# A decoder layer on one core: six moves in the first batch and in the passage to the expert part

## The chip, the cores and the metric

The kernel runs on one core of a Trainium2 chip. The time is device microseconds (us) of that core. Five engines work beside each other: TensorE (PE in the profile), VectorE (DVE), ScalarE (ACT), GpSimd (POOL) and SyncE (SP), which here issues every transfer. An engine runs its own instructions in the order in which they are written; between engines only semaphores order the work.

## The reference

The input is x of 16 batches, 256 tokens and 512 features, and a context of the same shape. In short:

```python
h = x * rsqrt(mean(x*x) + 1e-6) * norm_w
q, k, v = heads(h @ Wq.T), heads(h @ Wk.T), heads(h @ Wv.T)      # 8 heads of 64, rope on q and k
beta, ig, og = sigmoid(h @ Wbeta.T + bbeta), ...                 # three gates per token and head
M_t = beta_t * M_(t-1) + ig_t * scale * k_t v_t^T ;  y_t = (q_t M_t) * og_t
x = layernorm(x + y @ Wout.T + bout)
r_t = 0.9 * r_(t-1) + ctx_t * ctx_t ;  x = layernorm(x + x * r_t)
xn = layernorm(x) * gamma + beta ;  x = layernorm(x + x + gelu(xn @ w1[e] + b1[e]) @ w2[e] + b2[e])
```

The last line has 8 experts, each for a fixed eighth of the tokens of each of four parts, with 2048 hidden features; gelu is the exact one. All is float32.

## The kernel before

Every product is made three times to keep float32 precision (`exact_product`, lines 82 to 86): high by high, high by low, low by high. So each operand is split in a high part, which ScalarE copies, and a low part, which GpSimd or VectorE subtracts.

The first half of the run has 16 batches. `body(b)` of each engine does a part of batch b (projections, rope, gates, decay scans), a part of batch b-1 (scores, weighted values, output projection, memory of the context) and a part of batch b-2 (the second norm). Inside, eight slots `n` mix them; the order is written out by hand. The eight scans of a batch (L929, one for each head) turn the forget gates, spread over all partitions in `f_all`, into the table `decays`; `weigh` (L963) multiplies two heads' scores by it. Batch 0 has an order of its own: after slot 3 it has done two scans, the other six come at the end of the body together with the low parts of the output weights (L892).

The second half runs the experts: `up` into `v_ps` and `gate_ps`, gelu there by ScalarE (L684), split by VectorE (L1090, L1092), `down` into four banks. The weights come in slabs of 1 MB, `w1_raw` and `w2_raw`, two buffers each, which lie over tiles of the first half. The passage is `body(15)` and `body(16)`, where the last two batches run beside the first expert's tokens (statistics, `expert_normalize` L679, `turn_tokens` L1341, `token_high` L666, `token_low` L1079), its first slabs and its first two `up` blocks.

Places that the text speaks of:

- `rope_parts(b, j)` (L952 to L954) writes rotated q and k of token block j; `rotate(b, j)` on GpSimd adds them (L769) and applies the output gate (L773); `turn_qk` (L1218) transposes; `keep_qkT` (L559) copies.
- `residual(b)` (L781) adds the bias to x. The next load of x (L341) waits for it.
- `gate(b)` (L552) is the sigmoid. In the kernel before it waits from batch 1 on for all scans of the batch before, because the spread of the gates (`spread_f`, L372, L375, L376) overwrites `f_all`.
- `sum_gates` (L897, L903) multiplies the gates' sums by the rms row, which goes through HBM (`store_rms` L361, `spread_rms` L367).
- `grow_memory` (L581) puts the context's memory into `c_both`; `add_memory` (L997) multiplies it into `res`; `norm_stats` (L986, L990) follows.

Of the kernel before, what the change touches and what calls it, by code (L numbers as in the profile page):

```python
# [95 lines left out]
def layer_program(nc, scope, x, xT, ctx_in, norm_w, wT, wgT, bg, woutT, bout, gamma, beta, w1, b1, w2, b2,  # L96
# [189 lines left out]
    w1_raw = [later("w1_raw0", home["f_all"], dt=F32), later("w1_raw1", home["rot"], dt=F32)]  # L286
    w2_raw = [later("w2_raw0", home["xT_raw"], dt=F32), later("w2_raw1", home["rot"] + half, dt=F32)]
# [46 lines left out]
    with nc.Block() as block:  # L334

        @block.sync
        def _(sp):
# [31 lines left out]
            def spread_f(b):  # L369

                sp.wait_ge(gates_done, b.after(1, 1))
                sp.dma_start(f_dram[b.odd].rearrange("(h t) -> h t", h=NH), gates[0:NH, :]).then_inc(f_stored, 16)  # L372
                sp.wait_ge(f_stored, b.after(16, 16))
                rows = f_dram[b.odd].rearrange("(h t) -> h t", h=NH)
                sp.dma_start(f_all[:, :, P:DW], rows.partition_broadcast(P)).then_inc(f_in, 16)  # L375
                sp.dma_start(f_all[:, :, 0:P], rows[:, P:L].partition_broadcast(P)).then_inc(f_in, 16)  # L376
# [11 lines left out]
            spread_f(Step(0))  # L388
            sp.dma_start(gamma_sb[:], gamma).then_inc(e_const_in, 16)
# [3 lines left out]
            def body(b):  # L393
                if (b + 1).within(B):
                    store_rms(b + 1)
                    spread_rms(b + 1)
# [67 lines left out]
            sp.wait_ge(f_stored, last.after(16, 16))  # L464
            load_w2(ahead, 0)
            sp.wait_ge(decay_done, last.after(NH, NH))
            load_w1(ahead, 0)
# [19 lines left out]
        def _(act):  # L487
# [58 lines left out]
            def gate(b):  # L546
                act.wait_ge(gates_summed, b.after(1, 1))
                if b.n >= 1:
                    act.wait_ge(f_stored, (b - 1).after(16, 16))
                    act.wait_ge(decay_done, (b - 1).after(NH, NH))  # L550
                    act.wait_ge(gates_turned, (b - 1).after(1, 1))
                act.activation(gates[:], gates_sum[:], ACT.Sigmoid, bias=gate_bias[:]).then_inc(gates_done, 1)  # L552
# [38 lines left out]
            def body(b):  # L591
# [9 lines left out]
                for c in range(KC):  # L601
# [10 lines left out]
                    if b.n == B and c == 0:  # L612
                        split_w2(Step(0), 0)
# [15 lines left out]
                if b.n == B - 1:  # L629
                    act.wait_ge(e_const_in, 16 * 3)  # L630
                    token_high(Step(0), 0)
                    token_high(Step(0), 1)
                    split_w1(Step(0), 0)
                    token_high(Step(0), 2)
                    token_high(Step(0), 3)
                    keep_qkT(b, 1)
                if (b - 1).within(B):
                    grow_memory(b - 1)
                if b.n == B - 1:
                    square_ctx(b)  # L640

# [66 lines left out]
        def _(pool):  # L708
# [74 lines left out]
            def body(b):  # L783
# [12 lines left out]
                if b.n == B:  # L796
                    split_w2(Step(0), 0)
                if b.within(B):
                    rotate(b, 0)
                if b.n == B - 1:  # L800
                    expert_scale(Step(0), 0)
                if b.within(B):
                    rotate(b, 1)
                if b.n == 0:
                    residual(b)
                elif (b + 1).within(B) and b.n >= 1:
                    residual(b + 1)
                if b.n == B - 1:
                    first_w1_low()

# [65 lines left out]
        def _(dve):  # L876
# [123 lines left out]
            def body(b):  # L1000
# [3 lines left out]
                for n in range(NH):  # L1004
# [13 lines left out]
                    if b.n == B and n == 5:  # L1018
                        split_hidden(Step(0), 0)
                    if b.n == B - 1 and n == 1:  # L1020
                        expert_stats(Step(0), 0)
                    if b.n == 0 and n == 0:
                        dve.wait_ge(w_lo, W_OF[1])
                    if b.within(B) and n == 3:
                        rope_parts(b, 0)
                        if b.n == 0:
                            gate_v(b, 1)
                            rope_parts(b, 1)
                        clear_f(b)
                    if b.within(B):  # L1030
                        for m in SCANS.get(n, ()):
                            if b.n != 0 or m < 2:
                                scan(b, m)
                    if b.within(B) and n == 6 and b.n != 0:
                        gate_v(b, 1)
# [26 lines left out]


# [400 lines left out]
```

## Time and profile before

| what | value |
|---|---|
| time, median of 3 runs (lowest, highest) | 1331.86 us (1327.94, 1332.89) |
| the profiled execution: its own time, its span | 1327.37 us, 1325.4 us |
| PE busy | 1292.0 us, 97% |
| DVE busy | 749.4 us, 57% |
| ACT busy | 505.4 us, 38% |
| POOL busy | 688.5 us, 52% |
| granted TensorE clock, mean | 0.993 |

The 40 slices of the page are 33.1 us each. TensorE's digit is 7 in the first of them and 9 nearly everywhere else; the clock digit is below 9 only in the second slice (33 to 66 us). Up to about 570 us the run is in its 16 batches, from about 600 us in its experts. A share of 97% says that a gain can only lie where TensorE waits or runs at a lower granted clock.

### The profile page before, as it was taken

The numbers are of one execution on the slowest core, as the hardware profiler recorded it, in microseconds if no ns is written. First come the engines' busy times: TensorE is split into PE (matmuls) and PEld (weight loads), VectorE is DVE, ScalarE is ACT, GpSimd is POOL, SyncE is SP. The second block draws the span as 40 slices with busy tenths as digits, with TensorE's granted clock in tenths as the row PEclk, the third lists the DMA queues.
The fourth block names the chain that finished last, engine by engine and source line by source line (L and its number), as shares of the span: only waits on it lengthen the run. The fifth ranks groups of instructions, "written<-read, shape, count | busy, mean of one in ns | idle before, by whom it ended". The sixth has DMA issues, their size and how long they took to land.

```text
span 1325.4 us, 17902 instructions
## 1 busy us (share of the span) xinstructions
PE 1292.0 (97%) x6334; PEld 1012.3 (76%) x6334; DVE 749.4 (57%) x1256; ACT 505.4 (38%) x723; POOL 688.5 (52%) x405
## 2 busy tenths in 40 slices
PE   7799999999999999989999999999999999999998
PEld 6467777777777777758888888888888888888886
DVE  5678888888888888863333343343243423432424
ACT  5233333333333333363343433534443435334330
POOL 3745444555454555446528437647374284375561
PEclk9889999999999999999999999999999999999999
DMA  7333333332333332432515407116135063071220
GB/s 258 97 97 113 113 112 112 102 94 94 111 112 112 112 112 82 143 112 88 191 40 174 152 0 262 64 37 225 64 116 207 1 212 112 0 262 64 73 87 32
DMA packets 107196, 150.67 MB, mean 114 GB/s; under 512 B 8744, under 2 KB 50704, under 8 KB 107152
## 3 DMA queue, kind: packets, MB, share of 16 engines
q1 hardware_dynamic: 107152, 150.08, 33.2%
q8 instruction: 28, 0.46, 0.1%
q14 instruction: 16, 0.13, 0.0%
HBM read 133.14 MB, written 16.92 MB: 113 GB/s over the span
## 4 chain that ended last, share of the span: by engine, by line
PE 55%; DVE 1%; ACT 1%; issue 1%; DMA 0%; POOL 0%; POOLq 0%; DVEq 0%
PE qk_ps L86 4%; PE qk_ps L85 4%; PE qk_ps L84 4%; PE v_ps L86 4%; PE v_ps L84 4%; PE gate_ps L86 4%; PE gate_ps L84 4%; PE gate_ps L85 4%; PE v_ps L85 4%; PE s_ps L84 2%; PE s_ps L86 2%; PE s_ps L85 2%; PE y_ps L84 2%; PE y_ps L86 2%; PE y_ps L85 2%; PE turn L1341 1%
## 5 line engine op out<-in xcount | busy, mean ns | idle before, releaser
L769 POOL TENSOR_TENSOR rot<-rot 128x1024 f32<-128x1024 f32 x32 | 88.3, 2760 | 184.9 <-DVE rot L954 184.9
L850 POOL TENSOR_TENSOR w_lo<-w_raw,w_hi 128x2048 fp32r<-128x2048 f32 x31 | 143.4, 4627 | 72.8 <-ACT w_hi L651 72.8
L842 POOL TENSOR_TENSOR w_lo<-w_raw,w_hi 128x2048 fp32r<-128x2048 f32 x32 | 147.8, 4619 | 11.7 <-ACT w_hi L661 11.7
L929 DVE TENSOR_TENSOR_SCAN decays<-f_all,diag 128x384 f32<-128x384 f32 x128 | 148.5, 1211 | 0.6
L1090 DVE CAST hid_hi<-gate_ps 128x512 fp32r<-128x512 f32 x62 | 42.9, 692 | 185.0 <-ACT gate_ps L684 184.8
L1090 DVE CAST hid_hi<-v_ps 128x512 fp32r<-128x512 f32 x62 | 42.9, 692 | 179.9 <-ACT v_ps L684 179.9
L684 ACT ACTIVATE gate_ps<-gate_ps,b_cols 128x512 f32<-128x512 f32 x64 | 42.2, 659 | 188.3 <-PE gate_ps L86 188.3
L814 POOL TENSOR_TENSOR rstd_b<-mean_var_b,ln_eps_b 128x4 f32<-128x4 f32 x15 | 3.0, 201 | 211.3 <-DVE mean_var_b L1075 211.3
L84 PE MATMUL qk_ps<-wqkv_hi,xT_parts 128*128 128x512 f32 x256 | 108.9, 425 | 1.9 <-DVE wqkv_lo L888 1.1
L86 PE MATMUL qk_ps<-wqkv_hi,xT_parts 128*128 128x512 f32 x256 | 102.3, 399 | 0.0
L84 PE MATMUL v_ps<-xnT_hi,w_hi 128*128 128x512 f32 x256 | 102.2, 399 | 0.0
L84 PE MATMUL gate_ps<-xnT_hi,w_hi 128*128 128x512 f32 x256 | 102.0, 399 | 0.0
L85 PE MATMUL qk_ps<-wqkv_lo,xT_parts 128*128 128x512 f32 x256 | 101.7, 397 | 0.0
L86 PE MATMUL v_ps<-xnT_hi,w_lo 128*128 128x512 f32 x256 | 100.8, 394 | 0.0
L86 PE MATMUL gate_ps<-xnT_hi,w_lo 128*128 128x512 f32 x256 | 100.7, 393 | 0.0
L85 PE MATMUL gate_ps<-xnT_lo,w_hi 128*128 128x512 f32 x256 | 100.5, 393 | 0.0
L85 PE MATMUL v_ps<-xnT_lo,w_hi 128*128 128x512 f32 x256 | 100.4, 392 | 0.0
L684 ACT ACTIVATE v_ps<-v_ps,b_cols 128x512 f32<-128x512 f32 x64 | 42.3, 662 | 151.8 <-PE v_ps L86 151.7
L86 PE MATMUL qk_ps<-w_hi,hid_lo 128*128 128x512 f32 x248 | 97.7, 394 | 0.0
L85 PE MATMUL qk_ps<-w_lo,hid_hi 128*128 128x512 f32 x248 | 97.5, 393 | 0.0
L84 PE MATMUL qk_ps<-w_hi,hid_hi 128*128 128x512 f32 x248 | 97.4, 393 | 0.0
L963 DVE TENSOR_TENSOR probs<-turn,decays 128x384 f32<-128x384 f32 x128 | 64.4, 544 | 40.6 <-PE turn L1232 40.6
(206 smaller groups left out, 3152.6 us busy)
## 6 DMA issues: line engine op xcount, KB each, us to landing
w_raw<-in_w SPq DMA_DIRECT2D x64, 1024.0 KB, 7.4
f_all<-f_dram SPq DMA_DIRECT2D x16, 1024.0 KB, 4.9
xT_raw<-in_xT SPq DMA_DIRECT2D x16, 512.0 KB, 5.8
x_both<-in_x SPq DMA_DIRECT2D x16, 512.0 KB, 4.8
f_all<-f_dram SPq DMA_DIRECT2D x16, 512.0 KB, 6.0
c_both<-in_ctx_in SPq DMA_DIRECT2D x16, 512.0 KB, 6.5
x_dram<-res SPq DMA_DIRECT2D x16, 512.0 KB, 7.2
x_both<-x_dram SPq DMA_DIRECT2D x8, 1024.0 KB, 5.2
```

What stands on the lines that cost most here:

```text
L84: eng.matmul(out, lhs_hi, rhs_hi, start=first, stop=False)
L85: eng.matmul(out, lhs_hi, rhs_lo, start=False, stop=False)
L86: return eng.matmul(out, lhs_lo, rhs_hi, start=False, stop=last)
L684: act.activation(up_ps[c % 2][:], up_ps[c % 2][:], ACT.Gelu, bias=b1_cols[:, bass.ds(e.after(FC, c), 1)]).then_inc(gelu_done, 1)
L769: pool.tensor_tensor(a, a, rot_b[j], ALU.add).then_inc(rot_done, 1)
L814: pool.tensor_tensor(e_rstd[n][:], e_mean_var[n][:, :, 1], e_ln_eps[:], ALU.add).then_inc(e_var_eps[n], 1)
L842: pool.tensor_tensor(w2_lo[s % 2][:], w2_raw[s % 2][:], w2_hi[s % 2][:].bitcast(F32), ALU.subtract)\
L850: pool.tensor_tensor(w1_lo[s % 2][:], w1_raw[s % 2][:], w1_hi[s % 2][:].bitcast(F32), ALU.subtract)\
L929: dve.tensor_tensor_scan(decays[:, n, :], f_all[:, n, :], diag[:], 0.0, ALU.mult, ALU.add).then_inc(decay_done, 1)
L963: dve.tensor_tensor(probs[:, n % 4, :], score_banks(b)[n % 2][:, 0:DW], decays[:, n, :], ALU.mult).then_inc(probs_done, 1)
L1090: dve.tensor_copy(high, up_ps[c % 2][:]).then_inc(hid_hi_done, 1)
L1341: mm = pe.transpose(turn[k % 2][:, m * P:(m + 1) * P], xn[:, m, k * P:(k + 1) * P], ident[:])
```

## The change

Six edits, in five engines' programs.

1. Buffers of the first slabs: `w1_raw0` goes over `xT_raw` (and the gates' tiles behind it), `w2_raw0` over `f_all`. SyncE now loads w1's slab first and w2's slab after the last scan.
2. ScalarE makes the high part of w1's slab ahead of all four `token_high`, and the high part of w2's slab straight after the last `keep_qkT` of `body(15)`, ahead of `grow_memory(14)`; before it stood in `body(16)`, behind `scale_x2(14)`. GpSimd makes w2's low part at the end of `body(15)`; before it did so in `body(16)` behind `norm_scale` and `context_low`.
3. A gelu of one column is put at the end of ScalarE's `body(15)`.
4. The first expert's token statistics come in parts: three `bn_stats` in slot 1, one in slot 2, the aggregation in slot 4. The first hidden block is split in slot 7, not 5.
5. Batch 0: the forget gates are cleared and the first two scans run ahead of `rope_parts(0, 1)`; GpSimd does `residual(0)` between its two `rotate`; `store_rms(1)` is issued ahead of three small loads.
6. `gate(1)` no longer waits for the scans of batch 0; in its place SyncE waits for them between the store of batch 1's gates and their spread into `f_all`.

```diff
-    w1_raw = [later("w1_raw0", home["f_all"], dt=F32), later("w1_raw1", home["rot"], dt=F32)]
-    w2_raw = [later("w2_raw0", home["xT_raw"], dt=F32), later("w2_raw1", home["rot"] + half, dt=F32)]
+    w1_raw = [later("w1_raw0", home["xT_raw"], dt=F32), later("w1_raw1", home["rot"], dt=F32)]
+    w2_raw = [later("w2_raw0", home["f_all"], dt=F32), later("w2_raw1", home["rot"] + half, dt=F32)]
...
                 sp.wait_ge(f_stored, b.after(16, 16))
+                if b.n == 1:
+                    sp.wait_ge(decay_done, NH)
...
             spread_f(Step(0))
+            store_rms(Step(1))
             sp.dma_start(gamma_sb[:], gamma).then_inc(e_const_in, 16)
...
                 if (b + 1).within(B):
-                    store_rms(b + 1)
+                    if b.n >= 1:
+                        store_rms(b + 1)
...
+            load_w1(ahead, 0)
+            sp.wait_ge(decay_done, last.after(NH, NH))
             load_w2(ahead, 0)
-            sp.wait_ge(decay_done, last.after(NH, NH))
-            load_w1(ahead, 0)
...
-                    act.wait_ge(decay_done, (b - 1).after(NH, NH))
+                    if b.n >= 2:
+                        act.wait_ge(decay_done, (b - 1).after(NH, NH))
...
-                    if b.n == B and c == 0:
-                        split_w2(Step(0), 0)
...
                 if b.n == B - 1:
+                    split_w1(Step(0), 0)
                     act.wait_ge(e_const_in, 16 * 3)
-                    token_high(Step(0), 0)
-                    token_high(Step(0), 1)
-                    split_w1(Step(0), 0)
-                    token_high(Step(0), 2)
-                    token_high(Step(0), 3)
+                    for k in range(KC):
+                        token_high(Step(0), k)
                     keep_qkT(b, 1)
+                    split_w2(Step(0), 0)
                 if (b - 1).within(B):
                     grow_memory(b - 1)
                 if b.n == B - 1:
                     square_ctx(b)
+                    act.activation(warm[:], one[:], ACT.Gelu)
...
-                if b.n == B:
-                    split_w2(Step(0), 0)
                 if b.within(B):
                     rotate(b, 0)
                 if b.n == B - 1:
                     expert_scale(Step(0), 0)
+                if b.n == 0:
+                    residual(b)
                 if b.within(B):
                     rotate(b, 1)
-                if b.n == 0:
-                    residual(b)
...
                 if b.n == B - 1:
                     first_w1_low()
+                    split_w2(Step(0), 0)
...
-                    if b.n == B and n == 5:
+                    if b.n == B and n == 7:
                         split_hidden(Step(0), 0)
                     if b.n == B - 1 and n == 1:
-                        expert_stats(Step(0), 0)
+                        token_stats(range(0, NM - 1))
+                    if b.n == B - 1 and n == 2:
+                        token_stats(range(NM - 1, NM))
+                    if b.n == B - 1 and n == 4:
+                        token_means()
...
                         if b.n == 0:
                             gate_v(b, 1)
-                            rope_parts(b, 1)
                         clear_f(b)
...
+                    if b.n == 0 and n == 3:
+                        rope_parts(b, 1)
...
+            def token_stats(ms):
+                dve.wait_ge(x2_in, 16)
+                for m in ms:
+                    dve.bn_stats(e_stats[0][:, m, :], x2[:, m, :]).then_inc(e_stats_done[0], 1)
+
+            def token_means():
+                dve.wait_ge(e_stats_done[0], NM)
+                dve.memset(moment[:], 0.0)
+                for m in range(NM):
+                    dve.bn_aggr(e_mean_var[0][:, m, :], e_stats[0][:, m, :]).then_inc(e_mean_done[0], 1)
```

## Rows read from the trace of the kernel before

**Rows 1.** Waits of TensorE, whole span: us in total, times, longest.

```profile
PE turn L1230 <- ACT qkT L559: 6.1, 2, 5.4
PE turn L1230 <- DVE probs L963: 4.2, 1, 4.2
PE s_ps L1245 <- DVE probs L963: 2.7, 1, 2.7
...
PE turn L1218 <- POOL rot L773: 2.1, 1, 2.1
PE v_ps L84 <- DVE v L936: 1.7, 1, 1.7
```

**Rows 2.** Busy time and granted clock (PEclk) by stretch, behind two waits.

```profile
46.70:51.10 4.40, 4.40 (x14) 2.75 (x14) 1.57 (x3) 0.00 (x0) 2.78 (x1) 0.50 0.11 13
...
69.45:75.20 5.75, 5.75 (x22) 3.85 (x23) 5.75 (x10) 0.38 (x1) 0.00 (x0) 0.50 0.63 199
```

**Rows 3.** Timeline of VectorE, first batches: start, us of all, [idle before].

```profile
32.21 1.22 DVE L952 TENSOR_TENSOR rot<-qk_ps,rope_x 128x1024 f32<-128x1024 f32 x1 [4.90 <-PE qk_ps L86]
...
34.69 3.96 DVE L929 TENSOR_TENSOR_SCAN decays<-f_all,diag 128x384 f32<-128x384 f32 x2
...
38.98 0.77 DVE L903 TENSOR_TENSOR gates_sum<-gates_sum,rms_rows 24x256 f32<-24x256 f32 x1
39.68 5.18 DVE L929 TENSOR_TENSOR_SCAN decays<-f_all,diag 128x384 f32<-128x384 f32 x6
44.79 2.46 DVE L892 TENSOR_TENSOR wout_lo<-wout_raw,wout_hi 128x512 fp32r<-128x512 f32 x4
...
63.91 4.57 DVE L929 TENSOR_TENSOR_SCAN decays<-f_all,diag 128x384 f32<-128x384 f32 x2
```

**Rows 4.** Timeline of GpSimd, first batches.

```profile
28.80 1.04 POOL L773 TENSOR_TENSOR rot<-rot,o_tok 128x512 f32<-128x512 f32 x1
34.71 3.12 POOL L769 TENSOR_TENSOR rot<-rot 128x1024 f32<-128x1024 f32 x1 [4.86 <-DVE rot L954]
...
39.44 10.04 POOL L781 TENSOR_TENSOR xb_both<-x_both,bout_all 128x1024 f32<-128x1024 f32 x1
```

**Rows 5.** Timeline of ScalarE, first batches.

```profile
45.03 0.51 ACT L552 ACTIVATE gates<-gates_sum,gate_bias 24x256 f32<-24x256 f32 x1 [10.64 <-DVE decays L929]
```

**Rows 6.** Timeline of SyncE's queue, first batches.

```profile
49.50 0.38 SPq L341 DMA_DIRECT2D x_both<-in_x  x1
...
57.09 0.37 SPq L375 DMA_DIRECT2D f_all<-f_dram  x1
```

**Rows 7.** DMA issues between 20 and 45 us: KB each, us to landing.

```profile
f_all<-f_dram SPq DMA_DIRECT2D x1, 512.0 KB, 7.0
```

**Rows 8.** Timeline of VectorE in the passage.

```profile
539.13 2.25 DVE L997 SCALAR_TENSOR_TENSOR res<-res,mean_var,c_both 128x512 f32<-128x512 f32 x2
...
547.72 2.47 DVE L1071 BATCH_NORM_STATS2 stats_b<-x_both 128x6 f32<-128x512 f32 x4 [3.33 <-DMA x_both<-x_dram]
...
581.17 1.41 DVE L997 SCALAR_TENSOR_TENSOR res<-res,mean_var,c_both 128x512 f32<-128x512 f32 x2
```

**Rows 9.** Timeline of GpSimd in the passage.

```profile
537.76 2.41 POOL L781 TENSOR_TENSOR xb_both<-x_both,bout_all 128x1024 f32<-128x1024 f32 x1 [0.43 <-DVE res L975]
...
574.69 4.53 POOL L837 TENSOR_TENSOR w_lo<-w_raw,w_hi 128x2048 fp32r<-128x2048 f32 x1 [0.91 <-ACT w_hi L651]
```

**Rows 10.** Timeline of ScalarE in the passage.

```profile
579.12 1.44 ACT L581 ACTIVATE c_both<-qk_ps,one,memory_raw 128x512 f32<-128x512 f32 x2
...
587.63 1.90 ACT L661 ACTIVATE w_hi<-w_raw 128x2048 fp32r<-128x2048 f32 x1
...
589.81 1.28 ACT L684 ACT_TABLE_LOAD   x1
```

**Rows 11.** Timeline of TensorE in the passage.

```profile
579.27 0.49 PE L1230 MATMUL turn<-qkT 64*128 64x128 f32 x4 [0.69 <-ACT qkT L559]
...
594.29 1.12 PE L1245 MATMUL s_ps<-probs,v 128*64 128x256 f32 x4 [2.73 <-DVE probs L963]
```

More of the change, by code:

```diff
@@ L801, in body @@
                     expert_scale(Step(0), 0)
+                if b.n == 0:
+                    residual(b)
                 if b.within(B):
                     rotate(b, 1)
-                if b.n == 0:
-                    residual(b)
-                elif (b + 1).within(B) and b.n >= 1:
+                if (b + 1).within(B) and b.n >= 1:
                     residual(b + 1)
```

## The prediction

> **What bounds the kernel now.** I read the page first. TensorE is busy 97% of the span (the table), so the shares of the other engines decide nothing by themselves. Then the waits of TensorE [rows 1]: they are few and large. Two lie in the first batches (5.4 us for the qkT copy L559, 4.2 us for the weighting L963, with 2.1 us for GpSimd's L773 ahead of them) and two in the passage (1.7 us for v, 2.7 us for the weighting). The reader is to see that nearly all other rows of that view do not exist: from 78 to 540 us and after 600 us TensorE runs through, so what is saved in either stretch arrives at the end whole, and what is added too. Third, the granted clock by stretch [rows 2]: after the 5.4 us wait TensorE has 0.50 for 4.4 us (1.2 GHz, not 2.4), after the 4.2 us wait 0.50 for 5.75 us. At half the clock half of such a stretch is lost: 2.2 and 2.9 us. Last the timelines of the other engines around the waits [rows 3 to 11], since each wait is the end of a chain.
>
> **One behaviour that decides much.** Some instructions of VectorE and GpSimd exclude each other. L997, with both inputs in SBUF, takes 1.41 us for two when GpSimd is idle, and 2.25 us when it begins at 539.13 while GpSimd's L781 runs to 540.17 [rows 8, 9]: it waits for the other's end, to the tenth. A scan is about 0.86 us (six in 5.18), but two of them took 3.96 us, and GpSimd's L769 beside them 3.12 instead of 2.4: the first scan, then L769 whole, then the second [rows 3, 4]. Against that, L781 at 39.44 took 10.04 us: it ended 2.3 us after the last L892 (44.79 + 2.46 = 47.25), so six scans and four L892 in a row never let it in [rows 3, 4]. The first pair says that they take turns, this one that a long row of VectorE keeps GpSimd out. I can't tell from the trace what makes the difference. The Trainium skill (SBUF — State Buffer, "SBUF: two separate sides") calls the shared pair of ports an exclusive lock, held for the whole instruction by whoever starts first, against a VectorE instruction with two SBUF inputs. By that rule L781 should have come in after L903, at 39.7; the row says 47.1.
>
> **The first batch, step by step (edits 5 and 6).**
> - Clear and scans. The second part of `f_all` is issued at 22.98 and lands 7.0 us later [rows 7], at 30.0. GpSimd's first `rotate` ends at 29.84 [rows 4] and `residual(0)` now stands next: it begins at 29.8 and holds to 32.2. The two scans wait for it and run 32.2 to 33.9. `rope_parts(0, 1)`, before at 32.21 to 34.6 [rows 3], now runs 33.9 to 36.3. So this move costs 1.6 us; were the landing a little ahead of 29.8 and the scans let through, nothing.
> - L769 of block 1 has GpSimd from 36.3 to 38.7. L903 waits for it and ends at 39.0. The rms row is there: its store is issued some 2 us earlier, and before it landed ahead of 38.98 as well.
> - `gate(1)` runs at 39.1 instead of 45.03 [rows 5]. It is no longer tied to the scans, so ScalarE is free for the qkT copy; that copy still needs L773 and the transposes.
> - Behind L903 VectorE has the same row as before: six scans, four L892, 7.6 us, 39.0 to 46.6. L773 asks at 38.8, in the position in which L781 asked before. Between the two ends (L773 done at 40.0 by turns, at 47.7 if kept out) I take 47.7, since the row of 39.44 has the same instructions of VectorE in front of it. Transposes and copies take 2.3 us at half clock: first scores at 50.0, 3.3 us later than the 46.70 before.
> - By then TensorE has been at work since 47.7, so the end of its slow stretch comes less late; I take 2.9 us of delay for what follows (2.4 to 3.3).
> - SyncE: L341 waited to 49.50 for `residual(0)`, now done at 32.2; behind it in the queue stood the store of batch 1's gates. Now that store goes at 39.6, is in HBM by about 45, the new wait for eight scans ends at 44.2, and `f_all` is spread at 45 instead of 57.09 [rows 6], landing at 52. What is queued behind the new wait is the next rms row and the loads of x, xT and context: all 10 us earlier than before even so.
> - The 4.2 us wait. Before, VectorE cleared f at 63.81 when the gates landed, then came two scans (4.57 us with GpSimd between) and L963 at 68.40. Now rope(1, 0) follows the projections (56.7 + 2.9 = 59.6) to 62.0; scans with L769 between them to 66.0; weighting to 67.0. TensorE arrives at 65.24 - 0.85 + 2.9 = 67.3 (65.24 is 69.45 less 4.21; the 0.85 is a short wait for rope that goes). No wait is left, and the 5.75 us at half clock become 2.9. Gain: 69.45 - 67.3 = 2.15, and 2.9: **5.0 us**. Next in line is the weighting of heads 6 and 7, about 0.8 us ahead of its reader.
> - If they take turns, L773 is done at 40.0, but GpSimd's rms and x_low(2), whose x now comes early, also cut into the row (3.3 us), which ends at 50.8; the gain is then 4.8, the same. Only if L773 comes in early and the row is otherwise whole (end 47.5) is it 8.0: bounds 0 and 8, taken 5.0.
>
> **The passage (edits 1 to 4).**
> - Statistics: VectorE waits for the tokens to 547.72 [rows 8] and then did 2.9 us of work ahead of L963 and v. Now three of four `bn_stats` (1.85 us) stand there: v comes 1.0 us earlier and the 1.7 us wait shrinks by as much. But the scans behind come only 0.4 us earlier, and TensorE next waits for their weighting: 0.4 is kept.
> - w1's high part leaves the middle of the four `token_high` (1.9 us), where it held back the third; transposes of the tokens then set the pace. The scores of batch 15 come at 577.9 instead of 579.27 [rows 11], 1.4 us earlier with the 0.4. GpSimd's w1 low part (4.53 us, [rows 9]) follows its `rotate` and ends at 578.3 instead of 579.2, in time.
> - w2's high part, 1.9 us, now at 577.7 to 579.6, ahead of `grow_memory(14)` (1.44 us, [rows 10]), which ends at 581.0 instead of 580.56.
> - w2's low part is what costs. GpSimd starts it at 579.6 and holds to 584.15 (4.55 us). `add_memory(14)` is L997 with two SBUF inputs; its inputs come at 580.3, after GpSimd has begun. Before, GpSimd was idle there and L997 ran at 581.17 in 1.41. Now it runs 584.1 to 585.5, the statistics to 587.0, and L963 for heads 2 and 3, queued behind on VectorE, to 588.0. TensorE arrives at 583.65 and waits 4.35 us.
> - The reward is real but sits behind it: w2's 1.90 us and the table load of 1.28 us [rows 10] leave the chain that ended in the 2.73 us wait at 594.29 [rows 11], which goes together with its slow stretch. The dummy gelu itself (1.3 + 0.2) ends at 585, hidden as the scores then wait anyway.
> - Sum: from 588.0, 6.5 us to the last values, 0.8 for them, 1.5 for the memory, and 2.2 lost to the clock after a wait of 4.35 (the two stretches of rows 2 lost 2.2 and 2.9): 599.0, against 598.04 before. **1.0 us slower.** Were L997 not held, it would be 593.2: 4.8 faster. Bounds -4.8 and +2.
>
> **Total.** -5.0 + 1.0 = -4.0 us: 1323.4 for the profiled execution (1327.37 before). That one was 4.5 us under the median of the runs; on the median I predict 1331.86 - 4.0 = **1327.9 us**.
>
> **Rivals.**
> - No collision in the passage. Speaks for it: nothing says that L997 must lose; against: L997 at 539.13 did lose, and here it comes second. 5.0 + 4.8 = 9.8: 1322.1 us.
> - The first batch does better: L773 slips in after L903 and the row then stays whole. For it: the turn that L769 got at 34.71. Against it: L781 did not get one at 39.44. 8.0 - 1.0 = 7.0: 1324.9 us.
> - Slower: strict turns in the first batch. GpSimd's x_low(2), context_low(0) and residual(1) cut in, the row ends at 50.8 or later, the clock stays low for the longer 2.9 us, and residual(1) still stands in front of the scans of batch 1, as before. Then the 4.2 us wait stays, the first batch gives 0, and the passage costs 2: 1333.9 us. It decides from the point where the last L892 ends later than about 57, for then residual(1) reaches the scans at 62.
> - The dummy gelu does nothing (a table load is still made at the first real gelu): 1.28 us on a chain that then has slack. It changes no case.
>
> **How the numbers follow.** The forecast has 50%, the first rival 15%, the second 23%, the third 12%. The forecast's own range is 1324 to 1331. The whole range is 1318 to 1334: the first rival less run-to-run differences (the three runs lie 5 us apart), and the slower one. Half a per cent, 6.7 us, is about what can be told from no change. Faster by more: all of the first rival, over half of the second, a tenth of the forecast: 0.35. Slower by more: 0.05. Same: 0.60.
>
> **What the profile after would show.** Right: `gate(1)` near 39 and f_all spread near 45; no wait for L963 near 67 and a clock of 1.00 there; L773 of block 1 long (about 9 us) and the 5.4 us wait for L559 in another form (L773 as releaser); in the passage one wait of 4 us for L963 near 588 with L997 long or late beside GpSimd's w2_lo, and no wait at the last values. Wrong: L773 about 1 us long; L997 starting at 581 while w2_lo runs; a new wait elsewhere between 78 and 540 us, which would mean that what is saved early is given back.

## The result, and the profile after

The changed kernel takes 1324.39 us (median of 20 runs, 1320.42 to 1327.43); the kernel before, run beside it, takes 1330.95 us (median of 20, 1326.49 to 1333.51). The ratio is 0.9951, with a 95% interval of 0.9941 to 0.9960: 6.5 us faster. The prediction said 1327.9 us, 4.0 us faster, in a range of 1318 to 1334.

The profiled execution of after is the fastest of its 20 (1320.42 us, span 1317.6). That matters below: three of the others lie within 2 us of it, sixteen 2.4 to 7 us above it, and it shows one of two courses that the first batch takes (the traces of kernels 2, 3 and 4, which have the same first batch, show the other). First the page, section 1 (busy us, share of the span, instructions):

```profile
PE 1290.5 (98%) x6334; PEld 1010.3 (77%) x6334; DVE 751.5 (57%) x1256; ACT 505.7 (38%) x724; POOL 685.3 (52%) x405
```

Waits of TensorE over the whole span of after (us in total, times, longest), which answer to [rows 1]:

```profile
PE turn L1248 <- DVE probs L965: 9.1, 3, 4.3
...
PE turn L1236 <- POOL rot L776: 0.8, 1, 0.8
PE turn L1248 <- ACT qkT L564: 0.7, 1, 0.7
PE v_ps L84 <- DVE v L938: 0.7, 1, 0.7
```

The 5.4 us wait for the qkT copy, the 2.73 us wait of the last values and 1.0 us of the wait for v are gone. L965 (L963 before) still costs 9.1 us: one wait of 4.3 us is in the first batch at a new place, the other of 4.3 us is in the passage and new.

**First batch.** Timeline of VectorE in after (start, us of all, [idle before]), to be read against [rows 3]:

```profile
29.25 3.82 DVE L931 TENSOR_TENSOR_SCAN decays<-f_all,diag 128x384 f32<-128x384 f32 x2
34.07 1.23 DVE L954 TENSOR_TENSOR rot<-qk_ps,rope_x 128x1024 f32<-128x1024 f32 x1 [1.00 <-PE qk_ps L86]
...
39.19 1.17 DVE L905 TENSOR_TENSOR gates_sum<-gates_sum,rms_rows 24x256 f32<-24x256 f32 x1 [2.38 <-DMA rms_rows<-rms_dram]
40.29 5.18 DVE L931 TENSOR_TENSOR_SCAN decays<-f_all,diag 128x384 f32<-128x384 f32 x6
45.41 2.46 DVE L894 TENSOR_TENSOR wout_lo<-wout_raw,wout_hi 128x512 fp32r<-128x512 f32 x4
...
59.16 3.97 DVE L931 TENSOR_TENSOR_SCAN decays<-f_all,diag 128x384 f32<-128x384 f32 x2
```

Timeline of GpSimd in after, against [rows 4]:

```profile
32.21 3.04 POOL L784 TENSOR_TENSOR xb_both<-x_both,bout_all 128x1024 f32<-128x1024 f32 x1
36.57 2.40 POOL L772 TENSOR_TENSOR rot<-rot 128x1024 f32<-128x1024 f32 x1 [1.32 <-DVE rot L956]
39.05 1.04 POOL L776 TENSOR_TENSOR rot<-rot,o_tok 128x512 f32<-128x512 f32 x1
44.49 3.43 POOL L738 TENSOR_TENSOR rms<-sumsq,rms_eps 128x2 f32<-128x2 f32 x1 [4.40 <-ACT squares L500]
```

Here VectorE's L905 waited 2.38 us for the rms row to land, GpSimd's L776 began first, at 39.05, and took its bare 1.04 us. The row of six scans and four L894 behind stayed whole. L738, a sum over two numbers in each partition that takes 0.2 us elsewhere, was then kept out until the end of that row: 3.43 us.

SyncE's queue in after, against [rows 6], and ScalarE, against [rows 5]:

```profile
35.56 0.38 SPq L341 DMA_DIRECT2D x_both<-in_x  x1
...
40.93 0.30 SPq L372 DMA_DIRECT2D f_dram<-gates  x1
45.56 0.37 SPq L377 DMA_DIRECT2D f_all<-f_dram  x1
```

```profile
40.40 0.51 ACT L557 ACTIVATE gates<-gates_sum,gate_bias 24x256 f32<-24x256 f32 x1 [4.15 <-DVE gates_sum L905]
```

The load of x goes at 35.56 instead of 49.50, the gates are made at 40.40 instead of 45.03, and `f_all` is spread at 45.56 instead of 57.09.

Three stretches of after, against [rows 2] (the last three figures of a row are the granted clock, the DMA share and GB/s): behind the 4.28 us wait of the first batch, where the old 4.2 us wait and its slow stretch stood, and behind the wait in the passage:

```profile
48.85:53.00 4.15, 4.15 (x19) 2.53 (x19) 1.02 (x2) 1.13 (x4) 4.15 (x2) 0.50 0.75 228
...
62.00:66.00 4.00, 3.97 (x26) 2.58 (x26) 4.00 (x6) 0.13 (x1) 1.89 (x2) 1.00 1.01 377
580.00:583.00 3.00, 2.93 (x16) 1.70 (x16) 1.37 (x4) 1.52 (x2) 2.85 (x4) 0.50 0.00 0
```

From 62 to 66 us TensorE runs through at its upper level, 2.4 GHz (1.00). After the wait of 4.28 us it has 1.2 GHz (0.50) for some 5.1 us, from 48.85 to about 54.0; after the one in the passage for 3.05 us, from 580.07 to 583.12. (In before, the two slow stretches of the first batches lie in the second and third slices of the page, and the clock digit is 8 in both.)

**Passage.** VectorE, GpSimd, ScalarE and TensorE in after, against [rows 8] to [rows 11]:

```profile
572.54 5.08 DVE L999 SCALAR_TENSOR_TENSOR res<-res,mean_var,c_both 128x512 f32<-128x512 f32 x2 [0.54 <-ACT c_both L586]
...
579.02 0.99 DVE L965 TENSOR_TENSOR probs<-turn,decays 128x384 f32<-128x384 f32 x2
```

```profile
571.85 4.57 POOL L844 TENSOR_TENSOR w_lo<-w_raw,w_hi 128x2048 fp32r<-128x2048 f32 x1 [1.72 <-ACT w_hi L664]
```

```profile
575.44 1.28 ACT L643 ACT_TABLE_LOAD   x1
```

```profile
580.07 0.80 PE L1248 MATMUL turn<-qkT 64*128 64x128 f32 x4 [4.30 <-DVE probs L965]
```

GpSimd's w2 part starts 0.7 us before L999; the first of the two L999 ends after it, and both together take 5.08 us instead of 1.41. The statistics and L965 follow, and TensorE has waited 4.30 us. The table load, but for its first 0.3 us, lies inside that wait.

**Executions side by side.** The first 25 us of one execution differ from those of another by up to 4 us: the first matmul of v's second half comes at 23.62 in the profile of before, at 25.50 in that of after, at 27.73 in that of another kernel with the same start. So I count two stretches of TensorE: the start (from that matmul to the first `s_ps<-wout_hi` of batch 0) and the rest up to the first `s_ps<-wout_hi` of batch 15, in which the passage lies.

```
profile of                                  start    rest
before                                      58.53   518.65
after                                       48.68   518.78
passage alone (edits 1 to 4)                58.30   520.03
start alone (edits 5 and 6)                 52.32   520.62
gates alone (edit 6)                        58.92   520.44
after, residual(0) in its old place         57.23   520.01
after, scans in their old place             49.17   519.92
after, rms store in its old place           52.63   519.74
after, w2 low part late                     51.11   513.61
after, both parts of w2 late                51.07   513.16
the same, VectorE waits for rotate          52.27   513.12
the same, scans in their old place          50.61   513.05
the last one, four wout_lo later            46.35   513.07
```

The profile of before had a quick rest: two others with the same passage show 520.4 and 520.6, and with the new passage 518.8 to 520.0.

### The profile page after: what moved, and what is told of

Its sections match the earlier page's. It is cut to its first block, busy times and chain, and to the rows that moved or that the text cites. A ratio compares the mean times of both kernels' runs of the same rounds, so it can differ in the third digit from the quotient of the medians.

```text
span 1317.6 us, 17903 instructions
## 1 busy us (share of the span) xinstructions
PE 1290.5 (98%) x6334; PEld 1010.3 (77%) x6334; DVE 751.5 (57%) x1256; ACT 505.7 (38%) x724; POOL 685.3 (52%) x405
## 4 chain that ended last, share of the span: by engine, by line
PE 57%; DVE 1%; ACT 0%; issue 0%; POOLq 0%; POOL 0%; DVEq 0%
PE qk_ps L86 5%; PE qk_ps L84 5%; PE qk_ps L85 5%; PE gate_ps L84 5%; PE gate_ps L86 4%; PE v_ps L84 4%; PE gate_ps L85 4%; PE v_ps L86 4%; PE v_ps L85 4%; PE s_ps L84 2%; PE s_ps L86 2%; PE s_ps L85 2%; PE y_ps L84 2%; PE y_ps L86 2%; PE y_ps L85 2%; PE turn L1359 1%
## 5 line engine op out<-in xcount | busy, mean ns | idle before, releaser
L687 ACT ACTIVATE v_ps<-v_ps,b_cols 128x512 f32<-128x512 f32 x64 | 42.3, 662 | 151.4 <-PE v_ps L86 151.4
L965 DVE TENSOR_TENSOR probs<-turn,decays 128x384 f32<-128x384 f32 x128 | 64.4, 543 | 40.7 <-PE turn L1250 40.7
```

Of the source, the lines that this page charges most:

```text
L687: act.activation(up_ps[c % 2][:], up_ps[c % 2][:], ACT.Gelu, bias=b1_cols[:, bass.ds(e.after(FC, c), 1)]).then_inc(gelu_done, 1)
L965: dve.tensor_tensor(probs[:, n % 4, :], score_banks(b)[n % 2][:, 0:DW], decays[:, n, :], ALU.mult).then_inc(probs_done, 1)
```

## The experiments

**1 and 2: each half of the change alone.** Kernel 1 is the kernel before with edits 1 to 4 (the buffers, splits, statistics and dummy gelu of the passage). Kernel 2 is the kernel before with edits 5 and 6 (the order of the first batch):

```diff
+                if b.n == 1:
+                    sp.wait_ge(decay_done, NH)
...
+            store_rms(Step(1))
...
-                    act.wait_ge(decay_done, (b - 1).after(NH, NH))
+                    if b.n >= 2:
+                        act.wait_ge(decay_done, (b - 1).after(NH, NH))
...
+                if b.n == 0:
+                    residual(b)
                 if b.within(B):
                     rotate(b, 1)
-                if b.n == 0:
-                    residual(b)
-                elif (b + 1).within(B) and b.n >= 1:
+                if (b + 1).within(B) and b.n >= 1:
                     residual(b + 1)
...
-                            rope_parts(b, 1)
...
+                    if b.n == 0 and n == 3:
+                        rope_parts(b, 1)
```

> Edits 1 to 4 alone (the passage); the first batch is as before. Theory A (what edits 1 to 4 save is taken back by GpSimd's w2 low part, which holds L997's inputs off): no change, between -1 and +1.5 us against the kernel before, with one TensorE wait of about 4.3 us for the weighting L963 in the passage and two L997 that take about 5.1 us together. Rival B (the passage carries part of the gain): 3 to 5 us faster, and then the first batch is worth only 2 to 4.

> Edits 5 and 6 alone (the first batch); the passage is as before. Theory A: the whole gain of the change, 6 to 10 us faster than the kernel before, with the waits of 5.4 and 2.1 us gone, one wait of about 4.3 us for the first weighting near 47 us, and none near 65 us. Rival B: 2 to 4 us faster. The passage still shows its 2.7 us wait.

The passage alone: 1330.94 us, ratio 1.0001 (0.9992 to 1.0011): worth nothing. The start alone: 1324.47 us, 0.9952 (0.9938 to 0.9966): the whole gain. In the profile of the passage alone L994 (L997 before) takes 5.10 us for two beside the 4.57 us of GpSimd, as in after. In the profile of the start alone there is no wait of 4.3 us near 47 us, which I had expected from after's profile. The course is the forecast's; waits of TensorE, whole span, then VectorE and GpSimd:

```profile
PE turn L1224 <- POOL rot L778: 8.4, 1, 8.4
```

```profile
38.15 2.39 DVE L908 TENSOR_TENSOR gates_sum<-gates_sum,rms_rows 24x256 f32<-24x256 f32 x1
40.47 5.18 DVE L934 TENSOR_TENSOR_SCAN decays<-f_all,diag 128x384 f32<-128x384 f32 x6
```

```profile
40.34 8.60 POOL L778 TENSOR_TENSOR rot<-rot,o_tok 128x512 f32<-128x512 f32 x1
```

Here the rms row had landed, so VectorE's L908 (L903 before) asked at 38.15 and stood in line while GpSimd's product ran. When that ended, L908 went, the scans followed, and L778 (L773 before), asking at 40.34, ended at 48.94, 0.9 us after the last `wout_lo` (48.04): 8.60 us for 1.0 us of work. The prediction said about 9. So there are two courses. What tells them apart in the traces is who asks first at the end of GpSimd's product, VectorE's rms sum or GpSimd's second product: in the six profiles with the long second product VectorE asked 0.4 to 2.1 us before that end, in after 0.2 us behind it. That is one profile against six, and no run set this order on purpose and got the short one.

**3 and 4: GpSimd's w2 part out of the way.** From after, the low part goes back behind `context_low` of body 16; in 4 ScalarE's high part goes back too, behind the first `y_high`.

```diff
+                if b.n == B:
+                    split_w2(Step(0), 0)
                 if b.n == 1:
                     residual(b)
...
                     first_w1_low()
-                    split_w2(Step(0), 0)
```

> The changed kernel, with GpSimd's w2 low part put back in body(16), now behind context_low; ScalarE's high part stays early. If the hold by that low part is what costs: the two L997 take 1.4 us together again, the 4.3 us wait near 580 us falls below 1 us, no low clock follows it, and the kernel is 4 to 6 us faster than the changed one (10 to 13 us under the kernel before). Rival: ScalarE's earlier high part, which makes the context memory 1.4 us later, is itself the cause: then less than 2 us is gained and a wait for the weighting of over 2 us stays.

> As the kernel with the low part late, and ScalarE's w2 high part also put back in body(16), behind the first y_high and ahead of scale_x2. If only GpSimd's hold matters: within 1 us of the kernel with the low part alone late (0.5 us less wait for the weighting of heads 2 and 3, as the memory comes earlier). Rival: the high part then holds up y_high of heads 2 and 3 and the gelu behind it, and 1 to 3 us come back at the last values.

Kernel 3: 1318.55 us, 0.9911 (0.9898 to 0.9925), 5.8 us under after by the medians, 5.3 by the ratios. Kernel 4: 1317.12 us, 0.9896 (0.9881 to 0.9911), perhaps 1.4 us more; the rest falls by 0.45 us from 3 to 4. Kernel 3's VectorE and GpSimd:

```profile
575.66 1.41 DVE L1000 SCALAR_TENSOR_TENSOR res<-res,mean_var,c_both 128x512 f32<-128x512 f32 x2 [0.54 <-ACT c_both L586]
```

```profile
582.97 4.56 POOL L845 TENSOR_TENSOR w_lo<-w_raw,w_hi 128x2048 fp32r<-128x2048 f32 x1
```

L1000 (L997 before) is back at 1.41 us for two, and the longest wait of TensorE for the weighting in this profile is 0.6 us. The collision is the cause of the 4.3 us wait, and it ate what the other edits of the passage bring. Kernel 4 did not bring the wait of the last values back; which of the edits that are left prevents it, no run separates.

**5 and 6: what frees the gates' store.** 5 is the kernel before with edit 6 alone; 6 is after with `residual(0)` behind the second `rotate` again.

```diff
+                if b.within(B):
+                    rotate(b, 1)
                 if b.n == 0:
                     residual(b)
-                if b.within(B):
-                    rotate(b, 1)
-                if (b + 1).within(B) and b.n >= 1:
+                elif (b + 1).within(B) and b.n >= 1:
                     residual(b + 1)
```

> The kernel before with edit 6 alone: gate(1) does not wait for batch 0's scans, SyncE waits for them instead. Theory (the second wait, at 69 us, is set by the load of x(2), which waits in SyncE's queue for residual(0)): scores of batch 0 start near 42 instead of 46.7 us, but the gates' store still stands behind L341 at 49.5, so f_all is spread at 57 as before and the wait near 69 us grows by what was saved: within 1 us of the kernel before. Rival (the sigmoid's wait is the whole cause): 4 to 6 us faster.

> The changed kernel with residual(0) back behind the second rotate. Theory: SyncE's load of x(2) waits for it again to about 49.5, so the gates are spread near 57 and the 4 us wait near 69 us and its low clock are back: 4 to 6 us slower than the changed kernel (the kernel before, within 2 us). Rival (the place of residual only matters for GpSimd's own time): within 1 us of the changed kernel.

5: 1329.74 us, 0.9984 (0.9970 to 0.9997), 1 to 2 us under before. 6: 1327.88 us, 0.9973 (0.9960 to 0.9986), 3 to 3.5 us slower than after, less than the 4 to 6 that I expected. SyncE's queue and GpSimd in 5:

```profile
49.53 0.38 SPq L341 DMA_DIRECT2D x_both<-in_x  x1
...
51.02 0.37 SPq L372 DMA_DIRECT2D f_dram<-gates  x1
56.27 0.37 SPq L377 DMA_DIRECT2D f_all<-f_dram  x1
```

```profile
39.48 10.02 POOL L784 TENSOR_TENSOR xb_both<-x_both,bout_all 128x1024 f32<-128x1024 f32 x1
```

ScalarE made the gates at 39.83, as early as in after. The store stood behind the load of x, and that behind the residual that was kept out for 10 us. The spread came at 56.27 (56.56 in 6), and TensorE waited for L966 (L963 before) 8.6 us in two waits, where before it had 5.4 for the copy and 4.2. Freeing the gates alone turns one wait into another; it takes `residual(0)` ahead to bring the spread to 45.

**7 and 8: two smaller parts.** 7 is after with `rope_parts(0, 1)` ahead of the first two scans again, 8 is after with the rms store of batch 1 back in body 0.

```diff
                             gate_v(b, 1)
+                            rope_parts(b, 1)
...
-                    if b.n == 0 and n == 3:
-                        rope_parts(b, 1)
```

```diff
-            store_rms(Step(1))
...
-                    if b.n >= 1:
-                        store_rms(b + 1)
+                    store_rms(b + 1)
```

> The changed kernel with the clear and the first two scans back behind rope_parts(0, 1). Theory (L773, the second half of rotate, is kept out whenever the gates' product L903 already waits for GpSimd's L769 and a long row of VectorE follows): with two scans ahead of L903, GpSimd's L773 comes in after the second scan, as in the kernel before, and lasts 1.6 us; the weighting then comes near 49 us: 1 to 2 us faster than the changed kernel. Rival (what counts is VectorE's total work behind the rope products): 1.5 to 2 us slower.

> The changed kernel with store_rms(1) back behind the three small loads. Theory: the rms row lands some 2 us later, after GpSimd's L769 has ended, so that L773 always gets its turn ahead of L903 and is 1.0 us long; the row of six scans and four low parts ends near 48: 2 to 3 us faster than the median of the changed kernel, whose profiled execution (the only one of its profiles with a short L773) shows this course. Rival (a later rms row only delays gate(1) and the row behind it): 1 to 2 us slower.

7: 1321.19 us, 0.9939 (0.9917 to 0.9960), with four of six runs at 1320.8 to 1321.2 and two at 1326.1 and 1326.9. By ratio 1.6 us under after, and the intervals overlap. Its profile is one of the quick four: the second product comes in behind the second scan and takes 1.57 us, as expected. Why two runs were 5 us longer, no trace shows. 8: 1324.55 us, 0.9953 (0.9935 to 0.9971), the same as after. I had thought that a later rms row would give the quick course every time; it landed at 38.16, still ahead of the end of GpSimd's product at 39.57. Moving the store brought the row no earlier either: its spread L367 was issued at 33.6 to 35.2 us in the four profiles with the store in its old place, and at 33.6 to 35.5 in the ten with the new one. VectorE and GpSimd in 8:

```profile
38.16 1.69 DVE L903 TENSOR_TENSOR gates_sum<-gates_sum,rms_rows 24x256 f32<-24x256 f32 x1 [0.71 <-DMA rms_rows<-rms_dram]
```

```profile
39.65 8.61 POOL L774 TENSOR_TENSOR rot<-rot,o_tok 128x512 f32<-128x512 f32 x1
```

**9: GpSimd's second product let in by force.** Kernel 4, and VectorE waits for it ahead of the six scans.

```diff
                 if b.n == 0:
+                    dve.wait_ge(qo_done, NT)
                     for m in range(2, NH):
```

> The kernel with both parts of w2 late, and one wait more: VectorE's six scans of batch 0 wait until GpSimd has ended rotate(0, 1). Theory (8.6 us for L773 is time in which a long row of VectorE keeps GpSimd out): L773 is 1.0 to 1.6 us long in every execution, the 8.4 us wait of TensorE for it falls to about 1, one of about 4.3 us for the first weighting takes its place, the row ends 1 us later (near 48.6), and the kernel is 2 to 4 us faster than without the wait (1313 to 1315). Rival (the row itself is the bound whoever comes first): within 1 us, or 1 us slower.

1318.73 us, 0.9905 (0.9886 to 0.9924): no gain over kernel 4 (0.9896). The product took 1.10 us, but VectorE's row began 1 us later, counted from TensorE's start, and stretched, and the wait moved to L967 (L963 before), 6.4 us. Behind it TensorE had 0.50 from 52.18 to about 60.8 us, where kernel 4 had it from 48.47 to about 52.2. Waits and half of the slow time are 11.5 us here and 10.3 in kernel 4, which is the 1.2 us that the start is longer. VectorE and GpSimd:

```profile
41.45 5.21 DVE L933 TENSOR_TENSOR_SCAN decays<-f_all,diag 128x384 f32<-128x384 f32 x6 [0.94 <-POOL rot L777]
46.57 4.62 DVE L896 TENSOR_TENSOR wout_lo<-wout_raw,wout_hi 128x512 fp32r<-128x512 f32 x4
51.12 1.01 DVE L967 TENSOR_TENSOR probs<-turn,decays 128x384 f32<-128x384 f32 x2
```

```profile
45.91 1.25 POOL L741 TENSOR_TENSOR rms<-rms,minus_half_a 128x2 f32<-128x2 f32 x1
47.14 2.90 POOL L745 TENSOR_TENSOR xT_parts<-xT_raw,xT_parts 128x1024 fp32r<-128x1024 f32 x1
```

This time GpSimd's L741 and L745 did get in between the four L896 (L892 before), which took 4.62 instead of 2.46 us.

**10: kernel 4 with the rope products ahead of the scans again** (7's edit).

> The kernel with both parts of w2 late, and the clear and first two scans of batch 0 back behind rope_parts(0, 1). Theory: L773 gets in behind the second scan (1.6 us long), as when the same was done to the changed kernel: 1 to 3 us faster than without it. Rival: no difference, as the gain seen there was chance between executions.

1316.27 us, 0.9886 (0.9868 to 0.9905): 1.3 us by ratio, within the uncertainty. The second product goes in at 41.12 (1.57 us), and the 8.4 us wait has become one of 2.06 and one of 2.99 us, for L967. What this saves, the clock takes back: it is at 0.50 from 42.75 to 46.0 and again from 52.8 to about 59.6, some 10 us, against 3.8 in kernel 4. Part of that second stretch:

```profile
52.80:58.20 5.40, 5.40 (x19) 3.79 (x16) 2.11 (x7) 0.96 (x3) 5.40 (x3) 0.50 0.32 78
```

**11: does a long row of VectorE keep GpSimd out?** Kernel 4 with four tests behind the last output: rows of eight scans (L1170) on VectorE, one or two sums of 128x1024 on GpSimd. It does this beside the whole computation, so its total of 1363.28 us says nothing else. GpSimd is released just ahead of the first scan (test 1), by the third scan (2), the same with a small memset behind each scan (3), and with two sums (4).

```diff
+            for t in (1, 2, 3):
+                pool.wait_ge(bench_go, t)
+                pool.tensor_tensor(rot_a[0], rot_a[0], rot_b[0], ALU.add).then_inc(bench_done, 1)
...
+                for m in range(count):
+                    op = dve.tensor_tensor_scan(decays[:, m % NH, :], f_all[:, m % NH, :], diag[:], 0.0, ALU.mult, ALU.add)
+                    if m == go_after:
+                        op.then_inc(bench_go, 1)
```

> The kernel with both parts of w2 late; behind its last output VectorE and GpSimd do four small tests on tiles that no longer matter, which adds some 50 us and changes no output. VectorE runs eight scans (0.86 us each) in a row; GpSimd one sum (L769's kind, 2.4 us). Test 1: GpSimd is released just ahead of the first scan. Test 2: by the third scan's end. Test 3: as test 2, with a one-column memset of VectorE between the scans. Test 4: released ahead of the scans, two sums one behind the other. Theory A (a waiting GpSimd gets in only if it asks before VectorE has several instructions queued; a long row keeps it out): test 1: in ahead of or just after the first scan, 2.4 to 3.3 us; test 2: kept out to the end of the eighth scan, about 6.7 us; test 3 the same as test 2, or, if a foreign instruction opens a gap, 3.3; test 4: first sum 2.4 to 3.3, second kept out, about 8. Theory B (they take turns at each instruction's end): no sum above 3.4 us in any test.

GpSimd in the tests:

```profile
1322.74 2.92 POOL L882 TENSOR_TENSOR rot<-rot 128x1024 f32<-128x1024 f32 x1 [8.27 <-DVE g_tok L1181]
1334.41 2.90 POOL L882 TENSOR_TENSOR rot<-rot 128x1024 f32<-128x1024 f32 x1 [8.75 <-DVE decays L1170]
1343.57 2.93 POOL L882 TENSOR_TENSOR rot<-rot 128x1024 f32<-128x1024 f32 x1 [6.26 <-DVE decays L1170]
1350.23 2.98 POOL L884 TENSOR_TENSOR rot<-rot 128x1024 f32<-128x1024 f32 x1 [3.72 <-DVE g_tok L1191]
1353.17 2.99 POOL L885 TENSOR_TENSOR rot<-rot 128x1024 f32<-128x1024 f32 x1
```

Each sum takes 2.90 to 2.99 us, its own 2.4 and about half a scan: it goes in at the end of the scan that runs when it asks. No row of eight scans kept it out, so the length of a row alone is not what keeps GpSimd out in the first batch.

**12: the gap filled.** Kernel 10 with the four `wout_lo` behind the first weighting of batch 0, since the output projection needs them only some 20 us later.

```diff
                         weigh(b - 1, n + 1)
+                        if b.n == 1 and n == 0:
+                            weights_low(3)
...
-                    weights_low(3)
```

> As the kernel with both parts of w2 late and scans behind the rope products, with the four low parts of the output weights (L892) moved behind the first weighting of batch 0. Theory (the first weighting stands behind the row of six scans and four L892, 7.6 us): the weighting comes 2.4 us earlier, near 46, and the wait of 4.3 us for it falls below 2.5, perhaps without a low clock: 2 to 4 us faster than without this move, near 1311. Rival (the next weighting, behind the L892 again, sets the pace): under 1 us.

1312.66 us (four runs, 1311.28 to 1313.93), 0.9861 (0.9839 to 0.9883): 18 us under before and 12 us under after. VectorE, GpSimd and TensorE:

```profile
42.46 5.18 DVE L933 TENSOR_TENSOR_SCAN decays<-f_all,diag 128x384 f32<-128x384 f32 x6
47.57 0.98 DVE L967 TENSOR_TENSOR probs<-turn,decays 128x384 f32<-128x384 f32 x2
48.48 2.47 DVE L896 TENSOR_TENSOR wout_lo<-wout_raw,wout_hi 128x512 fp32r<-128x512 f32 x4
```

```profile
48.39 4.82 POOL L745 TENSOR_TENSOR xT_parts<-xT_raw,xT_parts 128x1024 fp32r<-128x1024 f32 x1
```

```profile
48.60 0.49 PE L1250 MATMUL turn<-qkT 64*128 64x128 f32 x4 [0.53 <-DVE probs L967]
```

The first weighting comes as soon as the scans end, and TensorE goes on at full clock (0.49 us for four matmuls, where it was 0.80 in after at 48.85). It keeps that clock, where kernel 10 fell to 0.50 for 6.8 us:

```profile
48.60:60.00 11.40, 11.40 (x67) 8.21 (x68) 10.54 (x17) 2.29 (x5) 11.40 (x4) 1.00 0.45 141
```

Against kernel 10 the wait for the weighting is 2.5 us shorter, the slow stretch had cost 3.4, and a new wait of 1.2 us comes at 62.7: about 4.6 us, and the start is 4.3 us shorter (50.61 to 46.35). So more than half of the gain is the clock that did not fall. GpSimd's L745 is kept out by the four L896, 4.82 instead of 2.35 us, but nobody waits for it.

## Why the prediction was right, and where it was not

**The passage: the steps came as forecast, one term was too large.** w2's low part held off L997 (5.08 us for two; the forecast had it from 580.3 to 585.5, 5.2 us), L963 followed, TensorE waited 4.30 us (forecast 4.35), the wait of 2.73 us at the last values and the table load left the path. The clock took 1.5 us (half of 3.05 us at 0.50), not 2.2, and the rest of the span came out at 518.78 against 518.65 in the two profiles, or 519.7 against 519.9 on the means of all profiles with the new passage and w2 early (five) and with the old passage (three). Kernel 1 measured 0.0, between 1.1 faster and 1.5 slower by its interval; the forecast said 1.0 slower, and the clock term is 0.7 of this difference. The forecast had 5.8 us for the collision, from +1.0 to -4.8; kernel 3 measured 5.8 by the medians, 5.3 by the ratios. The rival of no collision is thus answered: the collision is real in every profile that has w2's low part there. The Trainium skill (SBUF — State Buffer, "SBUF: two separate sides") says that whoever starts first holds the shared port pair for its whole instruction; in the passage the trace agrees, with 4.57 us of GpSimd first and VectorE's L999 behind it. The prediction's "to the tenth" was too fine: at 539.13 an overlap of 1.04 us cost L997 0.84, and in after one of 3.88 us cost 3.67.

**The first batch: mechanism right, size 1.3 us short.** The start alone measured 6.3 us by its medians (6.4 by its ratio, 4.5 to 8.3 by the interval, so the 5.0 of the forecast is not excluded), and 6.2 by the start stretches of the two profiles. The term that was too large is the 1.6 us for moving the two scans ahead of the rope products. I let them wait for `residual(0)` and run 32.2 to 33.9. In the runs `f_all` was there sooner, the scans ran beside GpSimd's `rotate` (29.25 to 33.07 in after), and the rope products started when TensorE's projections released them: at 34.07 in after, or 32.19 once its TensorE's 1.88 us later start is taken off, against 32.21 before. Measured cost: 0 in after, 0.4 in the start alone (35.37 less 2.75). The row of six scans began at 40.47 there, 37.7 less the 2.75, where the forecast had 39.0: this is the 1.3. The waits explain the whole stretch. Between 38 and 76 us, TensorE's waits and half of its slow time add up to 17.7 us in before, 11.1 in the start alone and 7.7 in after: 6.6 and 10.0 us less, and the start stretches are 6.2 and 9.9 us shorter.

**L773.** The forecast put it at 47.7, kept out, and gave turns or an early L773 to rivals. Six profiles (kernels 2, 3, 4, 6, 8 and 11) show it kept out, 8.60 to 8.61 us; after's own shows the second rival's course, 1.04 us and a whole row, which the prediction had named as a sign of being wrong. There the start is 48.68 us instead of the 51.1 to 52.6 of kernels 2, 3, 4 and 8. That is 2.4 to 4 us more, and the second rival said 3.0. The step that missed in after's profile is "the rms row is there": VectorE waited 2.38 us for it, to 39.19 (kernels 6 and 8 waited for it too, 1.8 and 0.7 us). So the two courses that I held for alternatives are both real: after and kernels 2, 3 and 4 have the same first batch and do not take the same one. By the spread of the 20 runs the median probably belongs to the slower course; no trace shows it. Which of the two is the usual one, the rows of before could not tell: that the forecast took it is in part luck.

**The queue and the 4.2 us wait.** The gates at 40.40 (forecast 39.1), `f_all` spread at 45.56 (forecast 45), no wait for L965 at 62 to 66 us and a clock of 1.00 there: as forecast, and kernels 5 and 6 show that it hangs on `residual(0)`.

**The slower rival** (turns in the first batch, the row ending late and `residual(1)` in front of the scans) did not come: `residual(1)` ran at 53.3 to 55.7, ahead of them, since the load of x was 14 us earlier. Kernel 6 shows what it would have done: there the load is at 49.45, `residual(1)` runs at 62.59 beside the scans, which take 5.69 us for two, and TensorE waits 3.7 us before 69.72.

**The other waits.** The prediction says that nearly all other rows of TensorE's waits do not exist. Four more of over 1 us do: 2.9, 2.1 and 1.1 us in the first 20 us, which no edit touches, and 1.7 us for the tokens' transposes in the passage, which fell to 0.9 in after. The argument does not change by them.

**What is not settled.** My reason for keeping L773 out, a long row of VectorE, does not hold for scans alone (kernel 11). Yet each profile but that of kernel 9 shows a GpSimd instruction of the first batch kept out until the end of VectorE's row, for 2.8 to 10.0 us in all, and kernel 9, where VectorE had waited just ahead of it, shows GpSimd getting in between the `wout_lo`. In the first batch the scans stand behind a 24-partition sum and four `wout_lo` stand behind them, and both were missing in the tests; kernel 12 shows the four L896 alone keeping L745 out. Whether it is these instructions, or the way in which they follow one another, no run tells.

## What to carry to other kernels

When an edit takes several waits out of a chain and the total stays still, look at what the freed engine now does and with whom it shares SBUF: here a 4.6 us GpSimd instruction moved about 10 us earlier cost as much as all the rest of the passage won, and putting it back was worth 5 to 6 us. Before freeing an instruction, follow its result through the DMA queue: the gates were ready at 39.8 us in kernel 5, and their store left at 51.0 because of the load ahead of it. And in a start-up order, ask of each instruction on the engine that is late when its first reader comes: moving four `wout_lo` behind one weighting gave 3.6 us by the medians. Count the granted clock behind a wait with the wait: kernel 10 cut its waits by 3.3 us, had 3.1 us more of lost clock, and stayed within the uncertainty of kernel 4.

## What the runs showed of the hardware that I had not expected

- GpSimd and VectorE take turns at the end of each scan in the tests (2.90 to 2.99 us for a 2.4 us sum), but GpSimd is kept out for up to 10.0 us in the first batch. Even the sum over two numbers in each partition (L738) was, for 3.43 us instead of 0.2.
- The same first batch took two courses about 3 us apart, and in the traces they differ by whether a DMA landed before or after the end of a GpSimd instruction. One profile shows one of them, and here it was probably the rarer.
- The length of a wait did not fix the clock behind it. Behind one and the same 2.06 us wait the eight transposes took 1.09 us in before and in kernel 7, but 1.97 in kernels 10 and 12 (granted clock 0.50 from 42.3 to 44.0 in 12). Nor did the clock always fall at once: behind the 2.99 us wait of kernel 10 four matmuls took their usual 0.49 us, but from 52.8 us, 1.3 us later, the clock was 0.50 for 6.8 us, longer than behind the 8.37 us wait of kernel 4 (3.8 us). Behind the waits of 4.3 us the four matmuls took 0.76 to 0.80 us at once.
